# Decoder layer: the row maximum minus the scores formed by ScalarE, a new order of the jobs in the loop over pairs, and the cross weights split between the first jobs

**Profiler page.** The page is one execution under the profiler, slowest core; times in us unless marked ns, Lnnn a source line. Parts: engine busy times, 40 slices in busy tenths (PEclk is TensorE's granted clock), DMA queues, the critical chain, the costliest instruction groups (busy, mean ns, idle before and its releaser), DMA issues.

```text
span 1803.1 us, 52021 instructions
## 1 busy us (share of the span) xinstructions
PE 1601.0 (89%) x16033; PEld 1421.2 (79%) x16052; DVE 1517.7 (84%) x6181; ACT 1059.2 (59%) x2205; POOL 1055.4 (59%) x1172
## 2 busy tenths in 40 slices
PE   5599999999999999999999999999999999768898
PEld 4488888888888888888888888888888888654465
DVE  3698888888898888888888888888888888539876
ACT  3455565565565555555555565556655565449875
POOL 2376666676666666666666666666676666631000
PEclk9799999999999999999999999999999999879999
DMA  6000000000000000000000000000000000212055
GB/s 196 1 19 23 21 26 26 26 26 26 26 26 26 25 26 26 26 19 20 23 26 26 26 26 26 25 18 26 26 26 26 26 26 21 83 53 77 31 169 175
DMA packets 77732, 71.01 MB, mean 39 GB/s; under 512 B 6272, under 2 KB 77184, under 8 KB 77696
## 3 DMA queue, kind: packets, MB, share of 16 engines
q1 hardware_dynamic: 76736, 70.41, 12.1%
q10 hardware_dynamic: 960, 0.13, 0.1%
HBM read 45.36 MB, written 25.17 MB: 39 GB/s over the span
## 4 chain that ended last, share of the span: by engine, by line
PE 43%; DVE 20%; issue 16%; ACT 9%; POOL 5%; DMA 5%; SPq 1%; DVEq 0%; ACTq 0%; POOLq 0%
PE banks L107 11%; PE banks L109 10%; PE banks L108 10%; DMA x_in<-in_x_dram 4%; DVE xn L1089 3%; PE banks L770 2%; DVE sparse_in L1201 2%; PE banks L660 2%; DVE stats L1079 2%; PE banks L794 2%; DVE scores L1122 2%; PE banks L1664 1%; PE banks L755 1%; ACT sparse_in L915 1%; DVE tile_max L1769 1%
## 5 line engine op out<-in xcount | busy, mean ns | idle before, releaser
L555 POOL TENSOR_TENSOR exp_t<-exp_copy,exp_t 128x512 f16<-128x512 f32 x256 | 299.2, 1174 | 198.1 <-ACT exp_copy L954 197.2
L549 POOL TENSOR_TENSOR shifted<-scores,score_max 128x512 f32<-128x512 f32 x256 | 267.4, 1049 | 49.6 <-DVE score_max L1122 35.4
L1122 DVE CUSTOM_DVE_ANT_0 scores<-banks,mask 128x128 f32<-128x128 f32 x1024 | 231.8, 285 | 12.3 <-POOL shifted L549 2.6
L541 POOL TENSOR_TENSOR v_nat<-kv_copy,v_nat 128x512 f16<-128x512 f32 x128 | 145.2, 1134 | 95.6 <-ACT kv_copy L942 95.5
L952 ACT ACTIVATE exp_t<-banks 128x512 f16<-128x512 f32 x256 | 152.8, 597 | 73.4 <-PE banks L770 69.8
L939 ACT ACTIVATE q_t<-banks 128x512 f16<-128x512 f32 x128 | 72.9, 596 | 194.4 <-PE banks L109 193.7
L107 PE MATMUL banks<-ctx_t,cross_Wk 128*128 128x256 f32 x512 | 154.0, 301 | 5.9 <-POOL cross_Wo L260 5.8
L942 ACT ACTIVATE kv_copy<-banks 128x512 f32<-128x512 f32 x256 | 155.3, 607 | 4.8 <-POOL k_t L541 4.8
L770 PE MATMUL banks<-ident,shifted 128*128 128x128 f32 x1024 | 155.7, 281 | 0.2 <-POOL shifted L549 0.2
L541 POOL TENSOR_TENSOR k_t<-kv_copy,k_t 128x512 f16<-128x512 f32 x128 | 148.5, 1169 | 10.8 <-issue 6.7
L954 ACT ACTIVATE exp_copy<-banks 128x512 f32<-128x512 f32 x256 | 154.5, 604 | 0.0
(11 more groups left out here) (242 smaller groups left out, 5693.8 us busy)
## 6 DMA issues: line engine op xcount, KB each, us to landing
x_in<-in_x_dram SPq DMA_DIRECT2D x32, 256.0 KB, 2.8
ctx_in<-in_ctx_dram SPq DMA_DIRECT2D x32, 256.0 KB, 2.7
x_residual<-x SPq DMA_DIRECT2D x64, 128.0 KB, 1.7
x_normalised<-normed SPq DMA_DIRECT2D x32, 256.0 KB, 2.2
shared<-x_normalised SPq DMA_DIRECT2D x8, 1024.0 KB, 5.2
shared<-x_residual SPq DMA_DIRECT2D x16, 512.0 KB, 3.8
out_dram<-shared SPq DMA_DIRECT2D x16, 512.0 KB, 2.9
mask<-in_fside_Bx1xSxS_dram SPq DMA_DIRECT2D x64, 64.0 KB, 1.9
```

What stands on the lines that cost most here:

```text
L541: pool.tensor_tensor(hilo(dst, *at)[LO], src, hilo(dst, *at)[HI], ALU.subtract).then_inc(kv_split, 1)
L549: pool.tensor_tensor(shifted[:, q % 2], scores[:, q % 2], score_max[:, q % 2, :].unsqueeze(2).to_broadcast([P, QUAD, P]), ALU.subtract).th ...
L555: pool.tensor_tensor(exp_t[:, q % 2, LO], exp_copy[:, q % 2], exp_t[:, q % 2, HI], ALU.subtract).then_inc(exp_split, 1)
L1122: op = dve.tensor_tensor_reduce(scores[:, q % 2, h, :], sc_bank(q)[:, tile(h)], mask[:, b, :], 1.0, NEG, ALU.add, ALU.max, score_max[:, q ...
```

**Starting point.**

| | before |
| --- | --- |
| median of 3 runs | 1793.79 us (1792.17 to 1795.85) |
| the profiled execution: its time, its span | 1805.32 us, 1803.1 us |
| TensorE busy (matmul) | 1601.0 us, 89% of the span |
| VectorE busy | 1517.7 us, 84% |
| ScalarE busy | 1059.2 us, 59% |
| GpSimd busy | 1055.4 us, 59% |

**Computes.**

```python
x = x + attn(layernorm(x))              # one head, 256 wide: causal softmax, softmax over means of 4 keys,
                                        # softmax of a row in which only the 64 largest scores are not zero
x = x + xattn(layernorm(x), ctx, mask)  # 16 heads of 64; scores = q k^T + mask, softmax, values, output Wo
x = x + ffn(layernorm(x))               # 256 -> 1024 -> 256, gelu, inputs and weights rounded to 127 steps per tensor

def xattn(q, ctx, mask):
    scores = einsum('bhqd,bhkd->bhqk', qh, kh) + mask
    probs = softmax(scores, axis=-1)
    return einsum('bhqk,bhkd->bhqd', probs, vh) @ Wo
```

**Patch.** GpSimd's subtraction of the row maximum from a quad of scores (one instruction for four tiles) becomes four ScalarE activations, which form maximum minus score; the two exponentials then scale by -1. The jobs of the front get other numbers, and with them other banks, and the order of the jobs on TensorE, ScalarE, GpSimd and VectorE is written anew. The waits of a TensorE job for the job that made its input are left out where both use the same bank. The cross weights are transposed and split in three parts, the second among the start of pair 0, and each kind of product waits for its own weight alone; four copies are kept where there were two. The three maxima over all partitions (of the feed-forward weights, of its input, of the hidden layer) are taken by a TensorE transpose, a VectorE maximum over the row and a second transpose that spreads it, where GpSimd had partition_all_reduce; the weights' one moves from the first pair to the last.

The core of the diff. The hunks of ScalarE's and VectorE's orders are left out; they follow TensorE's.

```diff
--- before.py
+++ after.py
@@ -51,17 +51,17 @@
 
 
 
-(J_K0, J_K1, J_PT0, J_PT1, J_K2, J_X, J_AO, J_V0, J_G, J_V1, J_RAW, J_X1, J_K3, J_Q0,
- J_Q1, J_Q2, J_VV0, J_Q3, J_VV2, J_VV1, J_VV3, J_CTX) = range(22)
+(J_K0, J_K1, J_PT1, J_PT0, J_X, J_AO, J_V1, J_G, J_K2, J_V0, J_RAW, J_X1, J_K3, J_Q0,
+ J_Q1, J_VV0, J_VV2, J_Q3, J_Q2, J_VV1, J_CTX, J_VV3) = range(22)
 FJ = 22
 J_Q, J_K = (J_Q0, J_Q1, J_Q2, J_Q3), (J_K0, J_K1, J_K2, J_K3)
 J_VV = (J_VV0, J_VV1, J_VV2, J_VV3)
 KV = (J_K0, J_K1, J_K2, J_K3, J_VV0, J_VV2, J_VV1, J_VV3)
 LAST_K = J_K3
 OF_LAST_PAIR = ()
-OF_NEXT_PAIR = (J_X, J_V0, J_G, J_V1, J_RAW, J_CTX)
+OF_NEXT_PAIR = (J_X, J_V1, J_G, J_V0, J_RAW, J_CTX)
 same_bank = lambda k: range(k % 2, FJ, 2)
-WITH_HI = [J_PT0, J_PT1, J_X, J_V0, J_G, J_V1, J_X1, J_Q1, J_Q0, J_Q2, J_Q3, J_CTX]
+WITH_HI = [J_PT1, J_PT0, J_X, J_V1, J_G, J_V0, J_X1, J_Q0, J_Q1, J_Q3, J_Q2, J_CTX]
 
 BACK = ["pv0", "pv1", "pv2", "ct0", "pv3", "pv4", "ct1", "pv5", "out0", "pv6", "pv7", "ct2", "ct3", "out1"]
 BJ = len(BACK)
...
+    COPIES = 4
...
-    bank_of = lambda n: psum[:, PREP_BANK + n % 4, :]
+    N_T, N_A, N_VO, N_COL, N_ROW, CROSS = 0, 3, 4, 5, 6, 100
+    TURNS = [0, 1, 2, N_A, N_VO, *range(CROSS, CROSS + 4), N_COL, N_ROW, *range(CROSS + 4, CROSS + 16)]
+    bank_of = lambda n: psum[:, PREP_BANK + TURNS.index(n) % 4, :]
+
+    def begin(pe, n):
+        turn = TURNS.index(n)
+        if turn >= 4:
+
+            m = TURNS[turn - 4]
+            pe.wait_ge(cross_copied if m >= CROSS else fold_done, m - CROSS + 1 if m >= CROSS else m + 1)
+        return bank_of(n)
+
     cross_jobs = [(n, kt, g) for n in ("Wk", "Wv", "Wq") for kt in range(DT) for g in range(2)] + [("Wo", None, g) for g in range(4)]
...
-    def wait_cross(pe):
-        pe.wait_ge(cross_split, len(cross_jobs))
+    def wait_cross(pe, n):
+
+        pe.wait_ge(cross_split, 4 * ("Wk", "Wv", "Wq", "Wo").index(n) + 4)
...
-    def cross_hi(act, begin, end):
-        for k in range(begin, end):
+    def cross_hi(act, k0, k1):
+        for k in range(k0, k1):
             act.wait_ge(cross_full, k + 1)
-            act.activation(cross_part(k, HI), bank_of(N_CROSS + k), ACT.Copy)
-            if k >= 2:
-                act.wait_ge(cross_split, k - 1)
-            act.activation(cross_copy[:, k % 2, :], bank_of(N_CROSS + k), ACT.Copy).then_inc(cross_copied, 1)
-
-    def cross_lo(pool):
-        for k in range(len(cross_jobs)):
+            act.activation(cross_part(k, HI), bank_of(CROSS + k), ACT.Copy)
+            if k >= COPIES:
+                act.wait_ge(cross_split, k - COPIES + 1)
+            act.activation(cross_copy[:, k % COPIES, :], bank_of(CROSS + k), ACT.Copy).then_inc(cross_copied, 1)
+
+    def cross_lo(pool, k0, k1):
+        for k in range(k0, k1):
             pool.wait_ge(cross_copied, k + 1)
-            pool.tensor_tensor(cross_part(k, LO), cross_copy[:, k % 2, :], cross_part(k, HI).bitcast(F32),
+            pool.tensor_tensor(cross_part(k, LO), cross_copy[:, k % COPIES, :], cross_part(k, HI).bitcast(F32),
                                ALU.subtract).then_inc(cross_split, 1)
 
     def full(dve, n):
         dve.wait_ge(fold_full, n + 1)
...
-            def shift(q, n):
-
-                pool.wait_ge(sc_free, quad(n, q) + FREE)
-
-                if q >= 2:
-                    pool.wait_ge(et_full, quad(n, q - 2))
-                pool.tensor_tensor(shifted[:, q % 2], scores[:, q % 2],
-                                   score_max[:, q % 2, :].unsqueeze(2).to_broadcast([P, QUAD, P]),
-                                   ALU.subtract).then_inc(shift_ready, 1)
-
...
@@ -583,55 +583,49 @@
                 pool.tensor_scalar(shift2[:], scaled_mean2[:], -1.0, None, ALU.mult).then_inc(shift_x2, 1)
 
             if back:
+                keep_x1(i - 1)
                 exp_lo(1, i - 1)
+            if ahead:
+                reciprocal_deviation(i + 1, moments_x, moments, var_eps, eps_x, rstd, rstd_x)
+            if back:
                 exp_lo(2, i - 1)
             if front:
                 lo(J_K0, i)
             if back:
-                keep_x1(i - 1)
-            if ahead:
-                reciprocal_deviation(i + 1, moments_x, moments, var_eps, eps_x, rstd, rstd_x)
-            if back:
                 exp_lo(3, i - 1)
-                shift(5, i - 1)
-                shift(6, i - 1)
+            if front:
+                reciprocal_deviation(i, moments_x1, moments1, var_eps1, eps_x1, rstd1, rstd_x1)
+            if back:
                 exp_lo(4, i - 1)
             if front:
-                reciprocal_deviation(i, moments_x1, moments1, var_eps1, eps_x1, rstd1, rstd_x1)
+                lo(J_K1, i)
             if back:
                 exp_lo(5, i - 1)
-            if front:
-                lo(J_K1, i)
+                exp_lo(6, i - 1)
+            if ahead and front:
+                add_output_bias(i + 1)
+            if front:
                 lo(J_K2, i)
-            if back:
-                shift(7, i - 1)
-                exp_lo(6, i - 1)
+                lo(J_K3, i)
+            if back:
                 exp_lo(7, i - 1)
             if front:
-                lo(J_K3, i)
-                shift(0, i)
-            if ahead:
-                add_output_bias(i + 1)
-            if front:
                 lo(J_VV0, i)
-                shift(1, i)
-                exp_lo(0, i)
                 lo(J_VV2, i)
-                shift(2, i)
-                lo(J_VV1, i)
-                shift(3, i)
             if back and not front:
                 ffn_of["split_b2"](pool)
             if back:
                 x2_deviation(i - 1)
             if front:
+                lo(J_VV1, i)
+                exp_lo(0, i)
                 lo(J_VV3, i)
-                shift(4, i)
 
         weights_of["constants"](pool)
         body(-1, False, False, True)
-        weights_of["cross_lo"](pool)
-        ffn_of["weight_all"](pool)
+        weights_of["cross_lo"](pool, 0, 8)
+        add_output_bias(0)
+        weights_of["cross_lo"](pool, 8, 16)
         body(0, True, False, True)
         with pool.Fori(1, PAIRS - 1) as i:
...
-            def evacuated(k, n):
-                pe.wait_ge(fj_free[k % 2], evacuations(n, k))
+            def evacuated(n, job, *jobs):
+
+                other = [k for k in jobs if k % 2 != job % 2]
+                if other:
+                    pe.wait_ge(fj_free[max(other) % 2], evacuations(n, max(other)))
...
@@ -803,103 +811,110 @@
                 mm.then_inc(bj_full, 1)
 
             if back:
-                exp_transpose(3, i - 1)
                 weigh(0, i - 1)
             if front:
                 keys(0, i)
                 keys(1, i)
-                probs_transpose(0, i)
+            if back:
+                exp_transpose(3, i - 1)
+            if front:
+                probs_transpose(1, i)
             if back:
                 weigh(1, i - 1)
                 scores(3, i - 1)
+            if front:
+                probs_transpose(0, i)
+            if ahead:
+                x_transpose(i + 1)
+            if ahead and not front:
+                weights_of["fold_biases"](pe)
+            if back:
+                exp_transpose(4, i - 1)
+            if front:
+                attend(i)
+            if back:
                 weigh(2, i - 1)
+            if ahead:
+                fold_value(1, i + 1)
+            if ahead and not front:
+                weights_of["cross_transposes"](pe, 4, 8)
+            if ahead:
+                fold_query(i + 1)
+            if back:
                 heads_transpose(0, i - 1)
             if front:
-                probs_transpose(1, i)
                 keys(2, i)
             if back:
-                exp_transpose(4, i - 1)
-            if ahead:
-                x_transpose(i + 1)
-            if front:
-                attend(i)
-            if back:
                 weigh(3, i - 1)
+                exp_transpose(5, i - 1)
             if ahead:
                 fold_value(0, i + 1)
-                fold_query(i + 1)
+                raw_scores(i + 1)
+            if back:
+                exp_transpose(6, i - 1)
+            if front:
+                x1_transpose(i)
             if back:
                 weigh(4, i - 1)
-                exp_transpose(5, i - 1)
-            if ahead:
-                fold_value(1, i + 1)
+            if front:
+                keys(3, i)
+            if back:
+                exp_transpose(7, i - 1)
+            if back and not front:
+                ffn_peaks()
             if back:
                 heads_transpose(1, i - 1)
-            if ahead:
-                raw_scores(i + 1)
-            if front:
-                x1_transpose(i)
-            if back:
                 weigh(5, i - 1)
-                exp_transpose(6, i - 1)
-            if front:
-                keys(3, i)
+            if front:
                 queries(0, i)
                 queries(1, i)
             if back:
-                exp_transpose(7, i - 1)
```

(212 more changed lines are left out.)

223 lines of the change are left out of this document (96 added, 127 removed).

**Predicted.** TensorE was taken to bound the loop over the pairs. From 1793.8 us, 40 came off in the loop and 25 outside it, giving about 1729 us, range 1685 to 1788.

**Outcome.** Run time went down by 6.0%.

The kernel after takes 1690.37 us (median of 4 runs, 1685.66 to 1690.94) against 1794.82 us (1792.17 to 1799.68): a ratio of 0.940, 95% interval 0.938 to 0.942, or 104 us less.

The account below looks back on a forecast made before the run.

Parts of the forecast that it names:

- The direction and the bound: Whole kernel: faster by over 0.2%, chance 0.89; TensorE bounds the pair loop, working 44.0 of about 47.8 us a pair.
- The gain in the loop: Loop over the pairs: the new order gives back 1.3 of TensorE's 3.8 us standing a pair, some 40 us over 31 pairs.
- TensorE's wait for the normalised x: Pair loop: transposes of xn wait for VectorE's normalised x, the largest named wait, 2.3 us a pair.
- The matmul time of a pair: Pair loop: TensorE works 44.0 us of a pair of about 47.8 us and stands 3.8.
- The rival in the forecast: Pair loop: fixed order, ScalarE step before every exponential; 49.5 us a pair, 53 lost against 25 won, 1822 us; slower 0.08.
- ScalarE's new work: Pair loop: 32 activations of 396 ns add about 12.7 us a pair, taking ScalarE from 27.8 to about 40.5 us.
- Outside the loop: Before the loop and at the feed-forward turn: replaced reductions and moved weight splits save 25 us together.
- In front: Start and first pair: GpSimd's reduction (5.8 and 6.7 us) replaced, weight splits moved among the jobs; about 15 us saved.
- At the turn: Start of the feed-forward part: transposes replace GpSimd's reduction, which costs 5.9 and 6.9 us; about 10 us saved.

**Why the prediction was right, and which terms were wrong.**

**The main cause.** Before, VectorE's two normalises in a pair were held up by GpSimd instructions that ran beside them: a 128x256 instruction took 1043 ns on x and 849 ns on x1, where its shortest took 405 and 382. TensorE waited 2.1 us a pair for the result. With nothing done to the kernel before but two waits, which let GpSimd stand until VectorE has normalised, the instruction took 410 ns and the kernel 1736.4 us against 1809.5 on the same chip, a ratio of 0.960; the whole change has 0.940. In the loop that is 2.24 of the 3.32 us a pair, by the time from the first key matmul to the last, divided by 31 pairs. After the change the same instruction takes 423 and 414 ns, and with a GpSimd instruction put beside it again it takes 963 ns on x and the kernel 1726.9 us against 1690.4.

**A part of this is the clock.** Before, TensorE's clock fell to half for 3.4 us in 17 of 28 pairs, each time close to the end of a stand of 2.4 us for the normalised x. Pairs with such a stretch took 47.85 us, those with the same stand and the full clock 46.87. With the two waits alone, and after the whole change, no pair held one. An estimate from these figures: 17 of 28 times 0.98 us, or 0.6 us a pair, is what the clock took.

The Trainium skill, in "SBUF — State Buffer", section "Who interferes with whom", says that VectorE and GpSimd share a pair of SBUF ports, that a VectorE tensor_scalar can take that pair, and that the one that issues first has it for the whole instruction while the other is blocked. The traces agree for both sides. A normalise that began 0.07 us behind a GpSimd instruction of 1.04 us took 1.12 us and ended 0.15 us behind it, where two take 0.73 us when GpSimd is idle. And GpSimd's subtraction for the exponentials, 1174 ns in the mean, took 1.31 us before the change where it began 0.12 us behind a normalise (390.90 against 390.78), while that normalise took 0.41 us. The recorded starts alone do not tell who has the ports: the normalise that began at 720.13, 0.08 us ahead of GpSimd's subtraction (720.21), was held all the same.

**The direction and the bound: right.** The forecast was 1729 us with a range from 1685; the measured 1690.4 lies 5 us above that lower end. TensorE was forecast as the bound of the loop, with 3.8 us of standing in a pair of 47.8 us, to be reduced by the new order without ScalarE becoming the new bound. It stood 3.78 us a pair and now stands 1.09; ScalarE is at 36.7 of 44.41 us.

**The gain in the loop: the step that was mis-sized.** 1.3 us a pair, 40 us in all, were expected; 3.32 and 102.9 came. The forecast read TensorE's wait for the normalised x, 2.3 us a pair, as a matter of order alone, to be covered in part by other matmuls; what made the normalise long stands nowhere in it, and its 1.3 us are worked out from no row. The trace of before had the sign: a statistics instruction on the same 128x256 took 403 to 418 ns in the mean, and the normalises of x ranged from 405 to 1386. The matmul time of a pair, taken as fixed at 44.0 us, fell too, from 43.95 to 43.32, with the granted clock of the loop at 0.98 before and 1.00 after; the kernel with the two waits alone shows the same 1.00. So the larger part of the gain, 2.24 us a pair by the two waits alone, came from what the sum did not hold: a shorter normalise, and the clock with it.

**What the order and the move did.** With the subtraction given back to GpSimd in the new order a pair took 46.10 us, and TensorE waited 1.04 us a pair for GpSimd; so the order, with its banks and the waits it leaves out, is worth 1.63 and the move another 1.69 us on top of it. The move alone, in the old order, made the kernel 8% slower (1960.8 us): TensorE then waited for ScalarE's subtractions and key copies. The rival in the forecast, a busy ScalarE with a fixed list that holds the pair up (49.5 us), was thus real, at 52.6 us, in the old order and with the places that the four activations were given there; other places stay open. The parts do not add up one by one: each alone frees the normalise of x (424 and 425 ns) and leaves that of x1 held (673 ns in the new order, 1286 with the move alone). How the 1.1 us a pair between the two waits alone and the whole change divides into order and engine stays open. The wait that is left in the kernel with the two waits, 0.73 us a pair for the normalised x, is gone after the change.

**ScalarE's new work: somewhat less.** 12.7 us a pair were expected from 396 ns for one of 32 instructions. One takes 401 ns, but they overlap, four in 1.28 us in the trace, so that they occupy the engine 323.8 us in 32 pairs, 10.1 a pair.

**Outside the loop: 25 us expected, 11.8 found.** In front 15 were expected and 10.9 came: keys start at 44.7 us in place of 55.6, as they no longer wait for all sixteen weight splits, the last of which ended at 55.5. The 5.8 and 6.7 us around GpSimd's reduction lay behind that start, and their removal shows no gain: the step from pair 0's first keys to pair 1's took 49.9 us before and 50.7 after. In the same place GpSimd now stands 6.7 us for VectorE. At the turn 10 were expected. From the last keys to the end it is 0.9. The forecast counted the 5.9 and 6.9 us around GpSimd's reduction and took the new one as free. But its first transpose stands behind the transposes of the feed-forward weights, which now all come last, wait 6.2 us for ScalarE and still run for 5 us when the maximum is ready; from the maximum over the input to the first tile's maximum it took 13.6 us before and takes 15.2 after. A wait for GpSimd became a wait for TensorE.

**What to carry to other kernels.**

Compare the mean time of an instruction with its shortest, and with another of the same shape, before taking it as a cost: here a VectorE instruction from SBUF to SBUF that took two or three times its shortest was held by the GpSimd instruction beside it, and one wait a place gave the time back. The cure depends on the order: it paid in the old order, where GpSimd stood 0.95 us at a time in the mean for the normalise, and in the new order with the subtraction on GpSimd, where it stood 2.2 us at a time, it cost 9%. When work goes to a busier engine, its list has to be written anew with it; and where one wait is taken out of a chain, look for what stands in front of its replacement.

**What the hardware showed that was not expected.**

- How much of VectorE's time a GpSimd instruction beside it can take: 115.8 us of normalising before (64.2 and 51.6), 48.3 after (24.4 and 23.9), for the same 128 instructions.
- Standing cost TensorE twice in some kernels: the clock of the loop was 0.98 where it stood 3.8 us a pair, 1.00 at 2.1 or 1.1 us, and 0.95 at 5.5 us, in the kernel in which both the subtraction and GpSimd's standing held it (51.05 us a pair). But the amount alone does not decide it: with the subtraction alone on ScalarE TensorE stood 7.5 us a pair, and its clock was 0.99. What decides it stays open.
